# GpSimd takes the variance steps, score products, value scales and denominator column of a graph attention kernel

## What was changed

GpSimd now does, for every group, both variance steps in front of its root. For every part but the first it also does the value scale and the two steps of the denominator column, and for the parts from the third on the score product. VectorE keeps the cut of `u` and its two packed halves (`pack_word`), for which it waits on the first exponential alone. One semaphore of chained steps is split in three. The dots of the coming group stand one tile earlier in VectorE's order from group 1 on: tiles 0,1 at the fourth tile (before: the fifth), and 6,7 at the seventh, behind its value, instead of in front of the eighth word. ScalarE's order of centring does not change.

```diff
-        SCORED_AT, PACK_AT, NORM_FIRST_AT, SCORED_FIRST_AT = 1, 3, 5, 6
+        SCORED_AT, PACK_AT, SCORED_FIRST_AT = 1, 3, 6
         SCORED_SECOND_AT, PACK_SECOND_AT = 2, 3
         CENTRED_IN = ((), (), (), (0, 1), (2, 3), (4, 5), (6, 7), ())
         DOTTED_LAST = (2, 3)
         DOTTED_SECOND = ((), (), (4, 5, 6, 7)) + ((),) * (GROUP - 3)
         DOTTED_IN = (((), (), (), (), (), (0, 1), (), ()),) \
-            + (((), (), (), (), (0, 1), (2, 3), (4, 5), (6, 7)),) * (GROUPS - 1)
+            + (((), (), (), (0, 1), (2, 3), (4, 5), (6, 7), ()),) * (GROUPS - 1)
...
+            def norm_step(n, i):
+
+                act_tiles = slice(n * GROUP, n * GROUP + BY_ACT[n])
+                dve_tiles = slice(n * GROUP + BY_ACT[n], (n + 1) * GROUP)
+                if i == 0:
+                    pool.wait_ge(act_squares_ready, act_measured(n + 1))
+                    op = pool.tensor_scalar(var_eps[:, act_tiles], sum_sq[:, act_tiles], 1.0 / F, LN_EPS,
+                                            ALU.mult, ALU.add)
+                else:
+                    pool.wait_ge(aggregated, FIRST_STEPS + n)
+                    op = pool.tensor_scalar(var_eps[:, dve_tiles], mean_var[:, dve_tiles, 1], LN_EPS, None,
+                                            ALU.add)
+                op.then_inc(variance_ready, 1)
+
             def root(first, end, step):
-                pool.wait_ge(chain_step, step)
+                pool.wait_ge(variance_ready, step)
                 pool.tensor_tensor(rstd[:, first:end], var_eps[:, first:end], neg_half[:, 0:end - first], ALU.pow) \
                     .then_inc(rstd_ready, 1)
 
-            root(0, GROUP, NORM_STEPS)
+            def scores(p):
+
+                pool.wait_ge(s2_dotted, PARTS[p][1])
+                pool.wait_ge(rstd_ready, p)
+                pool.tensor_tensor(s2_all[:, tiles_of(p)], raw_s2[:, tiles_of(p)], rstd[:, tiles_of(p)],
+                                   ALU.mult).then_inc(s2_ready, 1)
+
+            def pack_value(p):
+
+                tiles = tiles_of(p)
+                n, k = PARTS[p][0] // GROUP, PARTS[p][0] % GROUP
+                column = values[:, n % VALUE_RING, k:k + PARTS[p][1] - PARTS[p][0], :, F]
+                pool.wait_ge(exp_ready, 2 * p + 2)
+                pool.tensor_tensor(value_scale[:, tiles], rstd[:, tiles], d_all[:, tiles], ALU.mult) \
+                    .then_inc(scale_ready, 1)
+                if n >= VALUE_RING:
+                    pool.wait_ge(word_used, (n - VALUE_RING + 1) * GROUP)
+                pool.tensor_copy(column[:, :, HIGH], d_all[:, tiles]).then_inc(column_step, 1)
+                pool.wait_ge(column_step, 2 * p + 1)
+                pool.tensor_tensor(column[:, :, REST], d_all[:, tiles], column[:, :, HIGH], ALU.subtract) \
+                    .then_inc(column_step, 1)
+
+            norm_step(0, 0)
+            norm_step(0, 1)
+            root(0, GROUP, 2)
             pool.wait_ge(r_word_ready, 2)
-            for k in range(GROUP // 2):
-                centre_second(k)
-            root(*PARTS[2], chain_normed(2))
-            root(*PARTS[3], chain_normed(3))
+            centre_second(0)
+            centre_second(1)
+            pack_value(1)
+            centre_second(2)
+            centre_second(3)
+            for i in range(2):
+                norm_step(1, i)
+                root(*PARTS[2 + i], 3 + i)
+                scores(2 + i)
+                pack_value(2 + i)
             for n in range(2, GROUPS):
-                root(n * GROUP, (n + 1) * GROUP, chain_before(n) + NORM_STEPS)
+                norm_step(n, 0)
+                norm_step(n, 1)
+                root(n * GROUP, (n + 1) * GROUP, 2 * n + 2)
+                scores(last_part(n))
+                pack_value(last_part(n))
...
             def finish_s2(p):
                 dve.wait_ge(s2_dotted, PARTS[p][1])
-                dve.wait_ge(rstd_ready, max(p, 1))
+                dve.wait_ge(rstd_ready, 1)
...
-            def pack(p):
+            def pack_word(p):
 
                 tiles = tiles_of(p)
-                n, k = PARTS[p][0] // GROUP, PARTS[p][0] % GROUP
-                column = values[:, n % VALUE_RING, k:k + PARTS[p][1] - PARTS[p][0], :, F]
-                dve.wait_ge(exp_ready, 2 * p + 2)
-                cut(u_high[:, tiles], u_all[:, tiles]).then_inc(chain_step, 1)
-                nc.vector.tensor_tensor(value_scale[:, tiles], rstd[:, tiles], d_all[:, tiles], ALU.mult) \
-                    .then_inc(scale_ready, 1)
-                if n >= VALUE_RING:
-                    dve.wait_ge(word_used, (n - VALUE_RING + 1) * GROUP)
-                nc.vector.tensor_copy(column[:, :, HIGH], d_all[:, tiles]).then_inc(chain_step, 1)
-                dve.wait_ge(chain_step, chain_normed(p) + 1)
+                dve.wait_ge(exp_ready, 2 * p + 1)
+                cut(u_high[:, tiles], u_all[:, tiles]).then_inc(u_cut, 1)
+                dve.wait_ge(u_cut, p + 1)
                 nc.vector.tensor_copy(high_half(u_word[:, tiles]), u_high[:, tiles]).then_inc(u_word_ready, 1)
                 nc.vector.tensor_tensor(rest_half(u_word[:, tiles]), u_all[:, tiles], u_high[:, tiles], ALU.subtract) \
                     .then_inc(u_word_ready, 1)
-                dve.wait_ge(chain_step, chain_normed(p) + 2)
+
+            def pack_first():
+
+                tiles = tiles_of(0)
+                column = values[:, 0, 0:PARTS[0][1], :, F]
+                dve.wait_ge(exp_ready, 2)
+                cut(u_high[:, tiles], u_all[:, tiles]).then_inc(u_cut, 1)
+                nc.vector.tensor_tensor(value_scale[:, tiles], rstd[:, tiles], d_all[:, tiles], ALU.mult) \
+                    .then_inc(scale_ready, 1)
+                nc.vector.tensor_copy(column[:, :, HIGH], d_all[:, tiles]).then_inc(column_step, 1)
+                dve.wait_ge(u_cut, 1)
+                nc.vector.tensor_copy(high_half(u_word[:, tiles]), u_high[:, tiles]).then_inc(u_word_ready, 1)
+                nc.vector.tensor_tensor(rest_half(u_word[:, tiles]), u_all[:, tiles], u_high[:, tiles], ALU.subtract) \
+                    .then_inc(u_word_ready, 1)
+                dve.wait_ge(column_step, 1)
                 nc.vector.tensor_tensor(column[:, :, REST], d_all[:, tiles], column[:, :, HIGH], ALU.subtract) \
-                    .then_inc(chain_step, 1)
+                    .then_inc(column_step, 1)
 
             def value_rest(n, k):
                 j = n * GROUP + k
                 if j in PART_STARTS:
 
-                    dve.wait_ge(chain_step, chain_normed(PART_STARTS[j]) + PACK_STEPS)
+                    dve.wait_ge(column_step, 2 * PART_STARTS[j] + 2)
                 dve.wait_ge(high_ready, j + 1)
...
-            for i in range(NORM_STEPS):
-                norm_step(0, i)
...
-            pack(0)
-
-            def last_scores(n):
-                for i in DOTTED_IN[n - 1][GROUP - 1]:
-                    dot_s2(n, i)
-                finish_s2(last_part(n))
-
+            pack_first()
 
             for g in range(GROUPS):
                 n = g + 1
@@ -840,9 +861,6 @@
                 if g == GROUPS // 2:
                     hinted = dve.mark_branch_hint_location()
                 for k in range(GROUP):
-                    if more and k == GROUP - 1 and g > 0:
-
-                        last_scores(n)
                     if g == 0 and k == 0:
 
                         dve.wait_ge(r_ready, 1)
@@ -853,29 +871,21 @@
                         weigh(g * GROUP + k)
                     if n > 1 and more and k == GROUP // 2:
                         means_of_group(n)
-                    if g > 0 and more and k == GROUP // 2:
-                        norm_step(n, 0)
-                        norm_step(n, 1)
                     if g == 0:
                         if k == SCORED_AT:
                             for i in OWN_DOTTED_AT:
                                 dot_s2(0, i)
                             finish_s2(1)
                         if k == PACK_AT:
-                            pack(1)
-                        if k == NORM_FIRST_AT:
-                            norm_step(1, 0)
+                            pack_word(1)
                         if k == SCORED_FIRST_AT:
                             for i in DOTTED_LAST:
                                 dot_s2(1, i)
-                            finish_s2(2)
                     if g == 1:
                         for i in DOTTED_SECOND[k]:
                             dot_s2(1, i)
-                        if k == SCORED_SECOND_AT:
-                            finish_s2(3)
                         if k == PACK_SECOND_AT:
-                            pack(3)
+                            pack_word(3)
                     if more:
                         for i in MEASURED_IN[g][k]:
                             measure(n, i)
@@ -885,18 +895,17 @@
                         for i in range(BY_ACT[1], GROUP):
                             measure(1, i)
                         means_of_group(1)
```

(15 more changed lines are left out.)

## What the kernel has to compute

```python
h = jnp.maximum(_layernorm(x, axis=-1), 0.0)          # x (8192, 256)
h = h @ W                                             # W (256, 256)
s1 = h @ a1
s2 = h @ a2
e = jax.nn.leaky_relu(s1[:, None] + s2[None, :], negative_slope=0.2)
e = jnp.where(adjacency > 0, e, NEG_BIG)              # adj (8192, 8192)
attention = jax.nn.softmax(e, axis=1)
out = x + jax.nn.elu(attention @ h)
```

## The kernel as it stood

| | us |
|---|---|
| time before, median of 3 runs | 201.51 (201.39 to 201.53) |
| profiled execution, span of the slowest core | 199.2 (cores 198.3 to 199.2) |
| PE busy | 193.1 (97%), 1536 products of the sum and the rest |
| VectorE (DVE) busy | 166.5 (84%) |
| ScalarE (ACT) busy | 159.5 (80%) |
| GpSimd (POOL) busy | 23.7 (12%), 23 instructions |
| chain that ended last | PE 85%, DVE 7%, DMA 3%, issue 1%, ACT 1% |

### Profiler output for the unedited kernel

One profiled execution on the slowest core, in us unless ns is written; L12 is line 12 of the kernel. 1 busy time (PEld: TensorE's weight loads), 2 busy tenths in 40 slices (PEclk: granted clock), 3 DMA queues, 4 the chain that ended last, 5 costly groups with the idle time before them and its releaser, 6 DMA issues.

```text
span 199.2 us, 4693 instructions; the slowest of 8 cores (198.3 to 199.2 us)
## 1 busy us (share of the span) xinstructions
PE 193.1 (97%) x1710; PEld 171.9 (86%) x1710; DVE 166.5 (84%) x488; ACT 159.5 (80%) x366; POOL 23.7 (12%) x23
## 2 busy tenths in 40 slices
PE   8998999999999999999999999999999999999991
PEld 8997888888888888888888888888888888888871
DVE  0599989999999999999999999999999966015564
ACT  2788789898999999999999999999999800036653
POOL 1031922030300200030003000300210000000000
PEclk9999999999999999999999999999999999999998
DMA  5999999999999988986997689777550000000112
GB/s 123 213 355 328 401 298 327 314 337 329 306 280 296 336 283 270 294 303 235 308 314 263 253 290 313 266 271 247 211 211 5 0 0 3 0 0 30 53 53 79
DMA packets 7941, 43.80 MB, mean 220 GB/s; under 512 B 880, under 2 KB 1904, under 8 KB 3184
## 3 DMA queue, kind: packets, MB, share of 16 engines
q1 hardware_dynamic: 7776, 43.26, 66.3%
q10 hardware_dynamic: 144, 0.26, 0.5%
HBM read 42.47 MB, written 1.05 MB: 218 GB/s over the span
## 4 chain that ended last, share of the span: by engine, by line
PE 85%; DVE 7%; DMA 3%; issue 1%; ACT 1%; SPq 1%; DVEq 0%; ACTq 0%
PE acc L1069 28%; PE acc L1073 27%; PE acc L1071 27%; DMA x_own<-x_own_pairs 3%; DVE dot_out L718 3%; DVE arena L778 1%; PE acc L1102 1%; DVE arena L766 1%; DVE out_rows_sb L921 1%; SPq L388 1%; PE acc L1111 1%; PE acc L1114 1%; PE acc L1118 1%; DVE stats L678 0%; DVE x_plus L915 0%
## 5 line engine op out<-in xcount | busy, mean ns | idle before, releaser
L1069 PE MATMUL acc<-arena 128*128 128x257 f16 x512 | 139.1, 273 | 1.0 <-DVE arena L778 1.0
L1073 PE MATMUL acc<-arena 128*128 128x257 f16 x512 | 139.0, 273 | 0.0
L1071 PE MATMUL acc<-arena 128*128 128x257 f16 x512 | 137.5, 273 | 0.0
L778 DVE SCALAR_TENSOR_TENSOR arena<-r_bc,u_word,arena 128x1024 f32<-128x1024 f32 (+1 forms) x65 | 82.1, 1263 | 3.2 <-PE acc L1073 2.9
L475 ACT ACTIVATE arena<-arena 128x1024 bf16<-128x1024 int32 x64 | 66.4, 1042 | 0.0
L1069 PEld LDWEIGHTS acc<-arena 128*128 128x128 f16 x512 | 50.1, 98 | 7.9 <-DVE arena L778 1.8
L1073 PEld LDWEIGHTS acc<-arena 128*128 128x128 f16 x512 | 50.1, 98 | 6.2
L1071 PEld LDWEIGHTS acc<-arena 128*128 128x128 f16 x512 | 50.1, 98 | 6.2
L526 ACT ACTIVATE arena<-arena,value_scale 128x256 f16<-128x256 f32 x64 | 30.0, 495 | 2.9 <-DVE value_scale L747 2.8
L766 DVE SCALAR_TENSOR_TENSOR arena<-arena,value_scale 128x256 f16<-128x256 f32 x64 | 30.1, 481 | 0.7 <-ACT arena L526 0.7
L452 POOL TENSOR_TENSOR rstd<-var_eps,neg_half 128x8 f32<-128x8 f32 (+1 forms) x9 | 15.6, 1738 | 113.8 <-DVE var_eps L707 109.9
(11 more groups left out here) (73 smaller groups left out, 103.0 us busy)
## 6 DMA issues: line engine op xcount, KB each, us to landing
arena<-adj_columns SPq DMA_DIRECT2D x31, 1024.0 KB, 7.8
arena<-x_nodes SPq DMA_DIRECT2D x6, 1024.0 KB, 10.3
x_own<-x_own_pairs SPq DMA_DIRECT2D x4, 256.0 KB, 5.9
arena<-adj_columns SPq DMA_DIRECT2D x2, 512.0 KB, 9.3
arena<-x_nodes SPq DMA_DIRECT2D x2, 512.0 KB, 12.9
out_rows<-out_rows_sb SPq DMA_DIRECT2D x8, 128.0 KB, 1.7
score_sb<-w_columns_attn ACTq DMA_DIRECT2D x1, 258.0 KB, 5.6
w_sb<-w_rows SPq DMA_DIRECT2D x1, 256.0 KB, 8.0
```

Of the source, the lines that this page charges most:

```text
L778: nc.vector.scalar_tensor_tensor(out=word[:, j % WORD_RING, rows], in0=r_bc[:, rows], scalar=u_word[:, j:j + 1], in1=mask[:, j % MASK_RING ...
L1069: nc.tensor.matmul(sums, high, value_high, start=(j == 0), stop=False)
L1071: last = nc.tensor.matmul(sums, high, value_rest, start=False, stop=False)
L1073: last = nc.tensor.matmul(sums, rest, value_high, start=False, stop=(j == TILES - 1))
```

## Measured

The edit hardly moved the run time (+0.29%).

The changed kernel takes 202.04 us in the median of 14 runs (201.6 to 202.68), the kernel before 201.49 us (201.16 to 201.99) beside it: a ratio of 1.0029, 95% interval 1.0018 to 1.0041. It is slower by 0.3%, about 0.6 us.

The account below looks back on a forecast made before the run. The prediction took TensorE, busy 97% of the span, to bound the kernel. It summed 0.14 us (prologue) and 0.2 us (close of group 1) to 0.34 us, so 201.2 us, with a range of 200.7 to 202.3.

Parts of the forecast that it names:

- VectorE about one microsecond ahead by group 1: By group 1: ScalarE's 1.85 us wait at 25.57 nearly vanishes, putting VectorE about one microsecond ahead.
- the rival: Group 1, word of tile 12: if ScalarE gains little, moved dots cost 0.8 us (202.3 us); chance of slower 0.23.
- The prologue: Before the first products: GpSimd takes over VectorE's two variance steps, 0.14 us off the end.
- The close of group 1: At the word of tile 15: TensorE's wait of about 0.2 us should go.
- Work off VectorE in the later groups buys nothing: Behind group 1: no gain expected, since VectorE's lead over TensorE only grows.

## Review

### Why the prediction of no clear difference was wrong

**The main cause.** The change did two things: GpSimd took over small operations, and the dot products of the coming group (the dots) moved up by one tile in VectorE's order. The prediction of 201.2 us (0.34 us faster) took the second for the weaker. Moving the dots costs more than GpSimd's help gives. With the dots back in their old places and all of GpSimd's new work kept, the kernel took 201.39 us where the kernel before took 201.88 (ratio 0.9966, 0.9951 to 0.9981); with the dots moved and nothing else, 204.13 us (1.0117, 1.0091 to 1.0143); with both, 1.0029. The cost sits at one place. In group 1 (tiles 8 to 15) the weight words that VectorE writes are barely ahead of TensorE. There VectorE comes to the moved pair of dots before ScalarE has centred its input, waits (1.14 to 1.19 us on seven cores, 2.01 on one), does the pair, and the word of tile 12 is late: TensorE stands for 0.54 to 1.63 us on six of eight cores. Putting the dots back in group 1 alone gave the whole gain (0.9964), although VectorE went on waiting 10.5 us in the other groups.

**The step that failed: VectorE about one microsecond ahead by group 1.** The prediction saw exactly this way to lose, named the word of tile 12, and gave it 0.8 us at 202.3 us in case ScalarE gained little. It then judged that ScalarE would gain 1.85 us, because its wait for the value scale would go. The wait did go: the high halves of tiles 4 and 5 were started 2.0 us earlier. But later ScalarE met the adjacency load of tile 10, waited 1.45 us for it, and started that mask at 34.24, where the kernel before had started it at 34.27. The load had been hidden behind ScalarE's own delay. It is issued when the masks of tiles 0 to 3 are done, at 21.55 us where the kernel before issued it at 21.62, and so ahead of the place where ScalarE won its time. The profile could have warned: in the kernel before the 16 DMA engines were busy for 0.99 of the stretch from 24 to 45 us, and one core already waited 0.52 us for this very load. On the two cores on which ScalarE waited for no load behind the first product, the lead did arrive and there was no gap. These were the two fastest cores, 197.7 and 198.1 us against 199.6 to 200.1. But even there the moved dots used the lead up: the word of tile 12 started 29.9 and 30.1 us after the first product, and 29.4 to 30.5 in the kernel before. In a kernel that left out half of the adjacency of tiles 8 to 11, six cores instead of two were without a gap. Its time, 1.0002 of the kernel before (0.9986 to 1.0019), does not say how much of the loss the late loads carry, since the kernel before with the same loads took 0.9985. That part stays open.

**The price of the rival** was too low. The prediction put the moved dots at 0.8 us if ScalarE gained little. With the dots moved and nothing else the kernel lost 1.17%, about 2.4 us, and TensorE had a gap of 1.7 us or more on every core: VectorE waits 1.89 us and then does both dots in front of the word. The rows of the kernel before already give about as much: the pair centred until 49.91, a dot of some 0.35 and a word of 1.27 us, one behind the other, end near 51.5, where TensorE wants the word near 49.8. The prediction gave a slower kernel a chance of 0.23, where the rows already showed the pair uncentred until 49.91 and VectorE free at 47.64.

**The prologue: right mechanism, term too small.** Taking two variance steps off VectorE was put at 0.14 us. The first product came 0.37 us earlier after the last mean (7.20 us instead of 7.57) on half of the cores, and with only these two steps moved it also came after 7.20 us on most. On the others the first adjacency was late and took part or all of it. The other 0.23 us is a hole in VectorE's stream in front of a dot, which went with them.

**The close of group 1: term right, gain not seen.** The prediction gave 0.2 us for the end of TensorE's wait in front of the word of tile 15. The wait was there, 0.11 to 0.19 us from start to start on seven cores and 0.59 on one (the busy time of 20.97 of 21.00 us hides it), and it was gone on every core, with the dots moved and with the dots back. But with the dots back TensorE came later to tile 2 (0.31 us on average, before 0.19), and on two cores to tile 16 (by 0.24 and 0.36 us). From first to last product the average core took 174.27 us, against 174.30 before. What the trace shows of the gain is thus the earlier start, 0.35 us on average, just under the 0.38 to 0.99 us of the measured interval. The sum of 0.34 us was near what GpSimd's work shows in the trace, by other terms than its own.

**What held.** Work off VectorE in the later groups buys nothing, and waits there cost nothing. TensorE took 100.32 us from tile 20 to tile 58 on every core of the kernel before and of the changed one, and with 10.5 us of VectorE waits the kernel with only group 1 put back equalled the one with every dot put back.

### What to carry to other kernels

Moving a step earlier in an in-order engine moves every step behind it later; ask what stands right behind the new place, how much that has in hand, and whether the input of the moved step is there by then. When a wait is taken from an engine, look for the next thing that this engine will meet (here a load that landed just as it was needed) before the gain is passed on to others. And judge a schedule where the lead is smallest: a wait of 1.2 us in group 1, with the two dots behind it, cost 0.6%, and five waits of about 2 us in later groups nothing.

### What the runs showed of the hardware

GpSimd's small operations have two prices. On 4 or 8 columns they take 0.19 to 0.25 us mostly, but 1.18 us in the median when they start while VectorE writes a word, and they end as the word ends. Core 0 of the changed kernel, group 5:

```profile
119.17 1.18 POOL L464 TENSOR_TENSOR s_all<-raw_s,rstd 128x8 f32<-128x8 f32 x1 [3.82 <-DVE dot_out L740]
...
120.96 0.20 POOL L473 TENSOR_TENSOR value_scale<-rstd,d_all 128x8 f32<-128x8 f32 x1 [0.60 <-ACT d_all L556]
```

```profile
119.02 1.27 DVE L807 SCALAR_TENSOR_TENSOR arena<-r_bc,u_word,arena 128x1024 f32<-128x1024 f32 x1
```

The word ran until 120.29, the score product until 120.35. Over all cores of the changed kernel, 138 small operations started within a word, with a median of 1.18 us and an end 0.07 us behind the word's; 254 started outside one, with a median of 0.21 us. The Trainium skill, "SBUF — State Buffer", section "Who interferes with whom", says that a VectorE instruction with two SBUF inputs contends with a GpSimd instruction that reads SBUF, and it calls the port pair that the two share an exclusive lock. The word reads two tensors in SBUF, and the trace agrees: the GpSimd operation that started second ended 0.07 us behind the word. Here it cost nothing in the end. ScalarE waited up to 2.2 us a group for the scores, and TensorE's pace from tile 20 on did not change.

VectorE's stream had a hole of 0.23 us in front of the dot at 16.10 in the kernel before. Two instructions fewer ahead of it made it vanish. No semaphore or engine explains it in the trace; its cause stays open.
